# Expert rows of the last mixture: written by index and read back plainly, instead of written plainly and gathered by index

## The diff under test

A third block of the routing product gives, for each sorted row, the number of its choice and token (DST), and padding rows point to row q of an extra first tile. GpSimd now writes each result tile to ys through DST by an indirect transfer (pool_put), which puts the rows in token order; the plain stores and the 64 gathers of "g" go. SyncE reads each group's 512 rows back by one plain load (sp_got) into one of eight buffers ROWS, which lie in WX; the loads of a half wait for its last eight puts. Mixture "f" works as before. The lists of ORDER change for GpSimd and SyncE (the steps of pool_post1 leave, those of pool_put and sp_got come in); the other engines' lists only have the new number of streams' closing steps. Diff without the digit lists:

```diff
@@ -28,6 +28,8 @@
 NX = 4
 EARLY = (2, 3)
 LEFT = 5
+PUT = (2, 3)
+NU = 8
 T0 = tuple(sum(TLS[:k]) for k in range(len(TLS) + 1))
 WE_N = 512 + 4 + 128
 
...
@@ -571,6 +575,7 @@
         MB = [MoeBufs(Area(nc, b0 + s * bsize, BS - VS - W, s), "e") for s in range(NS)]
         WB = [TileBufs(Area(nc, b0 + s * bsize, BS - VS - W, s), Area(nc, b0 + (s + 1) * bsize - 512 * NX, 128 * NX, s)) for s in range(NS)]
         GZ = [v3(Area(nc, b0 + s * bsize + 4 * (BS - VS - W), W, f"q{s}")("gz", W)[:, :], NT) for s in range(NS)]
+        ROWS = [WX[:, 512 * i:512 * i + 512].rearrange("p (t k d) -> p t k d", t=NT, k=2) for i in range(NU)]
         W2 = {"f": WX, "g": X1f}
         PSt = es.enter_context(nc.psum_tensor("PS", [128, 8, 512], F32))
 
...
@@ -1747,30 +1754,24 @@
                 for t in range(NT):
                     j = k0 + 2 * t + k
                     gk = GK[h][:, j:j + 1] if y == "g" else PGb[:, 2 * (NT * G + t) + k, 1:2]
-                    i = e.scalar_tensor_tensor(out=acc[:, t, :], in0=GOT[G % 2][:, t, k, :], scalar=gk, in1=acc[:, t, :], op0=ALU.mult, op1=ALU.add)
+                    rows = ROWS[G % NU] if y == "g" else GOT[G % 2]
+                    i = e.scalar_tensor_tensor(out=acc[:, t, :], in0=rows[:, t, k, :], scalar=gk, in1=acc[:, t, :], op0=ALU.mult, op1=ALU.add)
                 i.then_inc(*(sig.inc(G, "q_two", y) if k else o.inc()))
 
-        def pool_got(e, s, G, y):
-
-            h = half_with(G, y)
-            k0 = 2 * NT * (G - groups_of(h, y)[0])
-            last = 1 if y == "f" else 2 + h
-            if y == "f":
-                e.wait_ge(*bk.now())
-            for q in range(T0[last + 1] - 2 * NS, T0[last + 1]):
+        def pool_got(e, s, G):
+
+            e.wait_ge(*bk.now())
+            for q in range(T0[NH] - 2 * NS, T0[NH]):
                 e.wait_ge(*l_y.landed(q))
             if G >= 2:
-                e.wait_ge(*sig.at(G - 2, "q_two", y))
-            elif y == "g":
-                e.wait_ge(*sig.at(NG - 2 + G, "q_two", "f"))
+                e.wait_ge(*sig.at(G - 2, "q_two", "f"))
             for t in range(NT):
                 for k in range(2):
                     if t or k:
                         yield
-                    j = k0 + 2 * t + k
-                    rows, at = (ys[h], POS[h][:, j:j + 1]) if y == "g" else (yf, POSb[:, 2 * (NT * G + t) + k:2 * (NT * G + t) + k + 1])
-                    e.indirect_dma_start(out=GOT[G % 2][:, t, k, :], out_offset=None, in_=rows,
-                                         in_offset=bass.IndirectOffsetOnAxis(ap=at, axis=0)).then_inc(*l_got.inc(G))
+                    j = 2 * (NT * G + t) + k
+                    e.indirect_dma_start(out=GOT[G % 2][:, t, k, :], out_offset=None, in_=yf,
+                                         in_offset=bass.IndirectOffsetOnAxis(ap=POSb[:, j:j + 1], axis=0)).then_inc(*l_got.inc(G))
 
         def dve_post0(e, s, G):
             sm, x1 = PO[s], X1[:, NT * G:NT * G + NT, :]
...
@@ -1851,16 +1852,9 @@
 
         def dve_post1(e, s, G):
             yield
-            e.wait_ge(*l_got.landed(NG + G))
+            e.wait_ge(*l_rows.landed(G))
             dve_two(e, G, xi(G), "g")
             yield
-
-        def pool_post1(e, s, G):
-            yield
-            yield from pool_got(e, s, G, "g")
-            yield
-
-
 
         def groups_of(half, y):
             a, b = [HTS[NH * "fg".index(y) + h] // NT for h in range(NH)]
@@ -1885,7 +1879,7 @@
             k = NH * "fg".index(y) + half
             e.wait_ge(*sig.at(k, "r_ids"))
             for j in range(2 * HTS[k]):
-                i = e.matmul(ps(0, 1)[:, 0:2 * TLS[k]], PB[k].row[:, j, :], PB[k].id[:, j, :, :].rearrange("p a q -> p (a q)"), j == 0, j == 2 * HTS[k] - 1)
+                i = e.matmul(ps(0, 1)[:, 0:PB[k].a * TLS[k]], PB[k].row[:, j, :], PB[k].id[:, j, :, :].rearrange("p a q -> p (a q)"), j == 0, j == 2 * HTS[k] - 1)
             i.then_inc(*sig.inc(k, "r_inv"))
             yield
             e.wait_ge(*sig.at(k, "r_tok"))
@@ -2002,7 +1996,9 @@
             e.tensor_scalar(P.id[:, :, 0, :], P.tile, c("part"), None, ALU.mult)
             tv = "p (t k) q -> p t k q"
             e.tensor_tensor(P.id[:, :, 1, :].rearrange(tv, k=2), P.tile.rearrange(tv, k=2), bc(bc(c("iota", 0, HT), 2, 2), 3, TILES),
-                            ALU.mult).then_inc(*sig.inc(k, "r_ids"))
+                            ALU.mult).then_inc(*(o.inc() if k in PUT else sig.inc(k, "r_ids")))
+            if k in PUT:
+                e.tensor_tensor(P.id[:, :, 2, :], P.tile, bc(c("iota", 1, 2 * HT + 1), 2, TILES), ALU.mult).then_inc(*sig.inc(k, "r_ids"))
             yield
             e.wait_ge(*sig.at(k, "r_e2"))
             e.tensor_scalar(R.m, R.e2, 1.0, None, ALU.add).then_inc(*o.inc())
@@ -2019,6 +2015,12 @@
             e.wait_ge(*sig.at(k, "r_inv"))
             e.tensor_copy(R.idf, ps(0, 1)[:, 0:TILES]).then_inc(*o.inc())
             e.wait_ge(*o.now())
+            if k in PUT:
+                to, none = R.ge[:, 0:TILES], R.ge[:, TILES:2 * TILES]
+                e.scalar_tensor_tensor(out=to, in0=ps(0, 1)[:, 2 * TILES:3 * TILES], scalar=128.0, in1=R.idf, op0=ALU.mult, op1=ALU.add)
+                e.scalar_tensor_tensor(out=none, in0=ps(0, 1)[:, 2 * TILES:3 * TILES], scalar=0.0, in1=c("iota", 0, TILES), op0=ALU.is_equal, op1=ALU.mult).then_inc(*o.inc())
+                e.wait_ge(*o.now())
+                e.tensor_tensor(DST[half], to, none, ALU.add)
             e.scalar_tensor_tensor(out=inv, in0=ps(0, 1)[:, TILES:2 * TILES], scalar=128.0, in1=R.idf, op0=ALU.mult, op1=ALU.add).then_inc(*sig.inc(k, "r_tok"))
             yield
 
@@ -2042,6 +2044,30 @@
 
 
 
+        def pool_put(e, s):
+
+            yield
+            for n_, q in enumerate(tiles_of(s, "g")):
+                half, i = part(q) - NH, q - T0[part(q)]
+                e.wait_ge(*sig.at(part(q), "r_tok"))
+                e.wait_ge(*sig.at(q, "t_y"))
+                e.indirect_dma_start(out=ys[half], out_offset=bass.IndirectOffsetOnAxis(ap=DST[half][:, i:i + 1], axis=0),
+                                     in_=WB[s].y[n_ % 2], in_offset=None).then_inc(*l_put.inc(q - T0[NH]))
+                yield
+
+        def sp_got(e):
+            yield
+            for G in range(NG):
+                half = half_with(G, "g")
+                if G == groups_of(half, "g")[0]:
+                    for q in range(T0[NH + half + 1] - 2 * NS, T0[NH + half + 1]):
+                        e.wait_ge(*l_put.landed(q - T0[NH]))
+                if G >= NU:
+                    e.wait_ge(*sig.at(G - NU, "q_two", "g"))
+                r = 128 + 2 * W * (G - groups_of(half, "g")[0])
+                e.dma_start(ROWS[G % NU], ys[half][r:r + 2 * W, :].rearrange("(t k p) d -> p t k d", k=2, p=128)).then_inc(*l_rows.inc(G))
+                yield
+
         def tiles_of(s, y):
 
             f = NH * "fg".index(y)
...
@@ -2116,12 +2139,10 @@
 
         def sp_stores(e, s):
             yield
-            for y in "fg":
-                for n_, q in enumerate(tiles_of(s, y)):
-                    e.wait_ge(*sig.at(q, "t_y"))
-                    rows = ys[part(q) % NH][place(q), :] if y == "g" else yf[128 * q:128 * q + 128, :]
-                    e.dma_start(rows, WB[s].y[n_ % 2]).then_inc(*l_y.inc(q))
-                    yield
+            for n_, q in enumerate(tiles_of(s, "f")):
+                e.wait_ge(*sig.at(q, "t_y"))
+                e.dma_start(yf[128 * q:128 * q + 128, :], WB[s].y[n_ % 2]).then_inc(*l_y.inc(q))
+                yield
 
         def pe_tiles(e, s, y, tiles, start):
             B = WB[s]
@@ -2204,7 +2225,7 @@
                     yield
                 e.wait_ge(*sig.at(q, "t_dn"))
                 if n_ >= 2:
-                    e.wait_ge(*l_y.landed(q - 2 * NS))
+                    e.wait_ge(*(l_y.landed(q - 2 * NS) if y == "f" else l_put.landed(q - 2 * NS - T0[NH])))
                 e.tensor_tensor(B.y[n_ % 2], ps(s, 0)[:, 0:128], w[:, 516:644], ALU.add).then_inc(*sig.inc(q, "t_y"))
                 yield
 
...
```

More of the change, by code:

```diff
@@ L179 @@
             "132021023031012312311103100130310222013230202110210133322321332213212100233002233033112312300212001003230323103211301102310013013032211210102012331232"
-            "0213222132001213323323322311232333332322233322333",
+            "02132221320012133233233223112323333323222333223330123",
         "act":
@@ L187 @@
             "213133031232123033012201332222013330223230102232302103332312113132000102003020111321123212002130212300311131303222132002201223333133122132300202003311"
-            "30010203131002102113010210013130311221120022102332321233221213323320022333233311332223332233",
+            "300102031310021021130102100131303112211200221023323212332212133233200223332333113322233322330123",
         "dve":
@@ L197 @@
             "123002031121312100121012222003020120321320011103233313113232311322213220020030303112201133313321220202213332200213333130013313222020211020330213313322"
```

(58 more changed lines are left out.)

## The computation

```python
def _L1_ffn_ref(x, Wg, W1, b1, W2, b2):
    D_MODEL, D_FF, N_EXPERTS, TOP_K = (128, 512, 8, 2)
    xs = x.reshape(-1, x.shape[-1])
    gate_logits = xs @ Wg
    weights, sel = jax.lax.top_k(gate_logits, TOP_K)
    weights = jax.nn.softmax(weights.astype(jnp.float32), axis=1).astype(x.dtype)
    h = jax.nn.relu(jnp.einsum('td,edf->etf', xs, W1) + b1[:, None, :])
    out_e = jnp.einsum('etf,efd->etd', h, W2) + b2[:, None, :]
    tok = jnp.arange(T)
    picked = out_e[sel, tok[:, None]]
    out = jnp.einsum('tk,tkd->td', weights, picked)
    return out.reshape(*B, x.shape[-1])
...
x = x + _L1_ffn_ref(_layernorm(x, axis=-1), L1_ffn_Wg, L1_ffn_W1, L1_ffn_b1, L1_ffn_W2, L1_ffn_b2)
```

## Where the time went without the edit

| what | value |
|---|---|
| median of 3 runs | 2206.26 us (2202.84 to 2207.6) |
| the profiled execution, its span | 2203.8 us |
| TensorE busy | 1897.0 us (86%) |
| VectorE busy | 1541.1 us (70%) |
| ScalarE busy | 1220.5 us (55%) |
| GpSimd busy | 931.4 us (42%) |
| tiles of the last mixture, results added | 1989.5 to 2161.5 us |
| GpSimd busy from 2000 to 2040, from 2130 to 2162, from 2175 to 2204 | 24.65, 23.16, 16.48 us |
| data moved from 2080 to 2104, from 2175 to 2204 | 230, 68 GB/s |

### Profiler output for the unedited kernel

How to read it: one execution, slowest core, us unless ns; L and a number is a source line. 1 busy time by engine, 2 the same in 40 slices (tenths; PEclk the granted TensorE clock), 3 DMA queues, 4 the chain that set the end, 5 groups by cost and what they waited for, 6 DMA issues and landing times.

```text
span 2203.8 us, 67984 instructions
## 1 busy us (share of the span) xinstructions
PE 1897.0 (86%) x27216; PEld 1567.8 (71%) x27216; DVE 1541.1 (70%) x4317; ACT 1220.5 (55%) x2841; POOL 931.4 (42%) x1140
## 2 busy tenths in 40 slices
PE   6788898999988998899979778869499999999992
PEld 4666676767767777677757567768378888889981
DVE  7478688787887878789757656575597665864332
ACT  6346775577755686557856344434354554444551
POOL 2542336423354333543244535235574222226466
PEclk9999999999999999999999789979799999999996
DMA  4000000000000000000010032787210000107884
GB/s 148 6 6 2 1 2 6 6 1 2 2 6 5 2 2 2 6 6 2 2 40 7 15 79 60 213 167 219 88 37 20 7 7 4 47 23 191 229 226 119
DMA packets 98343, 110.72 MB, mean 50 GB/s; under 512 B 32048, under 2 KB 72496, under 8 KB 97520
## 3 DMA queue, kind: packets, MB, share of 16 engines
q1 hardware_dynamic: 88944, 87.73, 14.4%
q0 software_dynamic: 9088, 18.63, 3.5%
HBM read 89.73 MB, written 16.58 MB: 48 GB/s over the span
## 4 chain that ended last, share of the span: by engine, by line
PE 60%; DVE 16%; ACT 9%; issue 7%; POOL 5%; DMA 2%; POOLq 0%; SPq 0%; DVEq 0%; ACTq 0%
PE PS L2171 6%; PE PS L2150 5%; PE PS L1614 4%; PE PS L701 4%; PE PS L1620 4%; PE PS L1087 4%; POOL GOT L1772 3%; PE PS L1102 2%; PE PS L1076 2%; PE PS L1063 2%; PE PS L1187 2%; DVE mx L1081 2%; PE PS L1094 2%; PE PS L1204 2%; PE PS L1198 2%
## 5 line engine op out<-in xcount | busy, mean ns | idle before, releaser
L2185 ACT ACTIVATE wh<-PS,we 128x128 f32<-128x128 f32 x624 | 172.8, 382 | 188.8 <-PE PS L2150 188.2
L2039 POOL DMA_INDIRECT wx<-x,INV x156 | 151.9, 974 | 195.1 <-PE PS L2162 93.5
L1081 DVE TENSOR_REDUCE mx<-PS 128x8 f32<-128x512 f32 x256 | 174.9, 683 | 65.4 <-PE PS L1076 37.9
L667 POOL TENSOR_TENSOR xrs<-xrs,Cs 128x2 f32<-128x2 f32 x112 | 79.7, 712 | 323.9 <-DVE xrs L659 323.1
L1083 DVE TENSOR_TENSOR P<-PS,mx 128x512 f32<-128x512 f32 x256 | 176.9, 691 | 8.8
L2150 PE MATMUL PS<-wxT,we 128*128 128x128 f32 x1248 | 167.4, 280 | 12.2 <-issue 12.2
L1087 PE MATMUL PS<-Cs,P 128*128 128x128 f32 x1024 | 159.0, 288 | 19.9 <-ACT P L1509 13.9
L1650 ACT ACTIVATE eh<-PS 128x256 f32<-128x256 f32 x256 | 93.5, 384 | 131.1 <-PE PS L1614 129.6
L2150 PEld LDWEIGHTS PS<-wxT,we 128*128 128x128 f32 x1248 | 154.4, 195 | 15.7 <-issue 15.5
L1087 PEld LDWEIGHTS PS<-Cs,P 128*128 128x128 f32 x1024 | 119.7, 146 | 50.3 <-ACT P L1509 22.6
L1614 PE MATMUL PS<-exF,WX 128*128 128x256 f32 x512 | 149.7, 393 | 3.8 <-DVE X L1670 3.5
(11 more groups left out here) (357 smaller groups left out, 5103.8 us busy)
## 6 DMA issues: line engine op xcount, KB each, us to landing
we<-in_wf SPq DMA_DIRECT2D x78, 322.0 KB, 3.8
we<-in_wl SPq DMA_DIRECT2D x78, 322.0 KB, 3.8
yf<-wy SPq DMA_DIRECT2D x78, 64.0 KB
ys<-wy SPq DMA_DIRECT2D x78, 64.0 KB
R<-in_wa SPq DMA_DIRECT2D x1, 3072.0 KB, 14.7
wx<-x,INV POOLq DMA_INDIRECT x156, 4.1
X<-in_x SPq DMA_DIRECT2D x4, 512.0 KB, 14.9
WX<-in_wf SPq DMA_DIRECT2D x1, 2048.0 KB, 7.7
```

The lines of the kernel that those rows point to most:

```text
L1081: e.tensor_reduce(A.mx[r], S3, AX, ALU.max).then_inc(*o.inc())
L2039: e.indirect_dma_start(out=WB[s].x[q // NS % NX], out_offset=None, in_=x1[k], in_offset=bass.IndirectOffsetOnAxis(ap=INV[k % NH][:, q - T0 ...
L2185: i = e.activation(B.h[:, 128 * f:128 * f + 128], ps(s, 1)[:, 128 * f:128 * f + 128], ACT.Relu, bias=w[:, 512 + f:513 + f])
```

## Measured

The kernel needs nearly the same time, 0.49% more.

The changed kernel takes 2216.29 us (median of 5 runs, 2211.87 to 2218.23) against 2204.43 us before (5 runs, 2202.49 to 2207.6): a ratio of 1.0049, with a 95% interval of 1.0034 to 1.0064. It is slower, by about 11 us, where 2200 us was forecast.

What follows compares the result with a forecast made beforehand. GpSimd's issue of transfers was to bound the last mixture: last put at 2177 plus 20.6 us behind it gives 2197.6 against 2203.8 in the profile, 6 us less. Measured, that is 2200 us, range 2189 to 2212.

Steps and rivals of the forecast that it cites:

- GpSimd becomes what bounds the mixture, at 2.5 us per tile: In the last mixture, GpSimd's issue of fetches and puts sets the pace: 2.5 us per tile against about 2.2 before.
- The last put at 2177: GpSimd's last put in the last mixture: 142 transfers left at 1.25 us give about 2174, routing and waits make 2177.
- 1 to 2 us for the longer routing and about as much for waits in the fixed order: Before the first fetch and in GpSimd's fixed order: two delays that move the last put from 2174 to 2177.
- 20.6 us behind the last put: After GpSimd's last put: 4.2 us to land, 3.8 first load, 7.1 five more, 1.3 adding, 4.2 storing and ending.
- The way to the other side: On GpSimd, waiting puts hold back fetches; TensorE idles 10 to 15 us, last put 2190, time 2213; slower 0.18.

## Afterwards

### Why the prediction was wrong

**The main cause.** The change moves 78 indirect transfers onto GpSimd while the last mixture still needs 78 others there, and at the pace measured here GpSimd starts one per 1.25 to 1.3 us at best. So the mixture takes 197.9 us in place of 172.0, and that 25.9 us gives back the 24.8 us won at the end, where 64 serial gathers disappeared (42.0 us behind the last tile became 17.2). Isolated, with SyncE's list of before: a kernel that stores its tiles plainly through SyncE and reads them back plainly, and so leaves out the reordering into token order, took 2188.21 us, 0.9914 of the kernel before; the same with indirect puts on GpSimd, and GpSimd's steps within the mixture ordered for them, took 2204.9 us, 1.0005 of it. Putting the rows by GpSimd costs 17 us, the whole gain of having no gathers at the end.

Part of that cost reaches the time through TensorE's clock. For the same count of records in the mixture TensorE was busy 159.9 us before, at a granted clock of 1.00, and 169.8 us after, at 0.96: 9.9 of the 25.9 us. After waits the clock fell to its lower level (0.50, or 1.2 GHz, from 2032.0 to 2035.0 us, behind an idle stretch). The forecast had no term for it. How much of it lengthened the mixture by itself, and how much was hidden behind GpSimd, no run tells.

**What made it slower rather than equal.** The change also came with new lists of steps (the fixed order in which an engine serves its streams) for SyncE and GpSimd over the whole second phase of the program. With the lists ahead of the last mixture put back alone, the changed kernel took 2203.34 us, 1.0007 (0.9991 to 1.0022) of the kernel before; a kernel with the lists of the change and everything else alike for time, its puts sorted, had 1.0064 (1.0039 to 1.009) on the same chip. That is the remaining half per cent. Even without it the change would not have been faster, where 6 us were forecast. The prediction took the diff's lists for bookkeeping and gave them no term. Which steps in them cost the time stays open: the profiled execution with the lists put back was the slowest of its twelve.

Point by point:

- *GpSimd becomes what bounds the mixture, at 2.5 us per tile.* The pace is right: 197.9 us for 78 tiles are 2.54 us each. But GpSimd is not alone. Under the new lists the weights, which SyncE loads, come late: TensorE's waits of over 1 us for weights were 3.3 us before and 13.9 us after, and with GpSimd relieved of the puts under the new lists they were 21.5 us, and the mixture still took 194.3 us. Under the old lists the same relief gave 176.7 us, with 9.6 us of such waits.
- *The last put at 2177.* This is the step that failed; it came at 2194.09. The forecast started the first fetch 1.5 us later than before, and it started 5.45 us later, of which the longer product (2.57 us against 1.76) and the operations behind it make about 1.3; the other 4.2 us were there already when the product began. And it allowed 197 us for 156 transfers where they took 210.3. At 1.25 us the 155 intervals alone are 193.8 us. Of the other 16.5 us, some 4 are the pace (0.98 us busy per transfer where the forecast had 0.95), 2 are three puts of 1.5 to 1.6 us, 2 are two small operations for the normalisation that stand between, and 8 are waits of a put for its tile (10.5 us in nine waits, less the 0.30 us that each has anyway).
- *1 to 2 us for the longer routing and about as much for waits in the fixed order* (2174 to 2177) was thus the term that was mis-sized. The routing's part held, at 1.3 us; the waits measured 8 us, and the later start, the slower pace and the two small operations had no term.
- *20.6 us behind the last put.* 4.6 us too long: it was 16.0 us, and errors of both signs stand in it. The put landed in 3.3 us and not 4.2, the six plain loads took 5.6 us and not 10.9, and storing 2.5 us and not 4.2; but the adding behind the last load took 4.5 us and not 1.3.
- *The way to the other side*, puts and fetches in one order so that GpSimd waits and TensorE with it, last put at 2190 and 2213 us: the outcome was near it, at 2194 and 2216, but this mechanism made only a part of it. It was to cost 10 to 15 us, and the waits of puts for their tiles measured 8. The time agrees with it also because the lists ahead of the mixture, which it did not contain, cost about half a per cent. What a count of issues would have shown: 155 intervals at 1.28 us are 198 us without a single wait, and then a wait of the engine moves its last transfer.

### What to carry to other kernels

Before work is moved out of a tail onto an engine, count that engine's issues through the whole stage and multiply by its start-to-start interval; if the product is as long as the stage, the tail comes back inside it. Here the kernel without any reordering shows what is to be won (0.9914 of the time), but it does not give the rows in token order; reordering them by puts on GpSimd cost the 17 us again, as much as the gathers at the end had. Where the order of steps is fixed by hand, a new order is a change of its own: it belongs in the sum, and a second limit in it (here the weight loads, which came late under the new lists) can hide what relieving the first would bring.

### What the runs showed of the hardware

- An indirect transfer of 128 rows of 512 bytes held GpSimd for 0.94 to 1.0 us in most cases, and the next started 0.30 us later where nothing else was waited for, whether it read or wrote DRAM (medians of 970 ns for fetches and 986 ns for puts after the change, 952 ns for fetches before). The Trainium skill, "DMA: Bandwidth & Descriptors", section "SWDGE vs HWDGE vs iDMA", says that for transfers issued from GpSimd a program on its cores computes the descriptors. The rows fit that: the engine is busy for each transfer, while the landings, 3.2 to 4.2 us after the issue in the median, overlap with the next issues. Whether the engine's time grows with the rows of a transfer no run here shows, as all have 128.
- Puts to scattered rows, with a tile's padding rows all written to one row of DRAM, cost no more than puts to neighbouring rows with padding rows of their own (mixture 197.9 and 200.1 us; the two were changed together). A put also landed no later than a plain store of the same 64 KB (medians 3.2 and 3.3 us).
- TensorE's granted clock was 1.00 (2.4 GHz) through the whole mixture before the change and 0.96 after it. Four of its five waits of over 1 us for weights after the change were followed by a stretch at 0.50 (1.2 GHz); the fifth, and the two before the change, were not.
- The transfer engines were less busy in the slower mixture: their share fell from 0.86 (2080 to 2104 us) to 0.69, and their data from 230 to 190 GB/s.

```profile
2080.00:2104.00 24.00, 24.00 (x215) 23.85 (x214) 6.31 (x24) 12.14 (x44) 10.73 (x12) 1.00 0.86 230
```

```profile
2080.00:2104.00 24.00, 19.42 (x157) 19.02 (x155) 4.78 (x19) 11.09 (x40) 17.32 (x18) 0.93 0.69 190
```

The two lines are the view of stretches, before and after: busy us of TensorE, its weight load, VectorE, ScalarE and GpSimd, then TensorE's granted clock (a share of 2.4 GHz), the transfer engines' share and GB/s. TensorE was busy all 24 us before, at a granted clock of 1.00, and 19.4 after, at 0.93.
